# Fp32 row-tile and column-tile zero products among TensorE's first products, with readers on the other engines

### What is the reference?

```python
xz = x @ W_in                                  # 128 -> 512
x_branch, z = jnp.split(xz, 2, axis=-1)
xc = silu(depthwise_conv4(x_branch) + conv_b)  # 256 channels
ssm = xc @ W_x                                 # B, C (16 states each) and dt
dt = softplus(ssm[..., -1:] + dt_bias); A = -exp(A_log)
h = h * exp(dt * A) + (dt * x) * B             # scan over 2048 tokens
y = (sum(h * C) + xc * D) * silu(z) @ W_out
x = layernorm(x + y)
x = layernorm(x + fp4_linear(silu(gate(x)) * up(x)))
```

### Which lines change?

The first 12 bfloat16 zero products become 8. They are followed by 12 fp32 products that contract over 32 partitions each (row tiles of the array, four at a time, into the four banks of `kd_banks`; 256, 256 and 512 columns), and by 8 fp32 products with 16 outputs each (column tiles, all into bank 0 of `row_banks`, 512 columns). ScalarE reads the results of the row tiles in two activations of 1024 and 2048 elements per partition, and TensorE waits for both before it projects. VectorE fills the 2048 columns of fp32 zeros and multiplies them twice (1024 elements each), GpSimd once, all into buffers of `weight`.

```diff
--- before.py
+++ after.py
@@ -235,6 +235,7 @@
         u_scaled = sb("u_scaled", [P, 2, TT, NH, P])
         bc_rows = sb("bc_rows", [2 * NS, T])
         pool_drive = sb("pool_drive", [P, 2, NH, T])
+        zeros_f = pool_drive[:, :, :, :].rearrange("p n h t -> p (n h t)")
         y_gated = sb("y_gated", [P, NH, T])
 
 
@@ -341,6 +342,9 @@
         ffn_loaded = sem("ffn_loaded")
         res_loaded = sem("res_loaded")
         zeros_ready = sem("zeros_ready")
+        zeros_f_ready = sem("zeros_f_ready")
+        tiled = sem("tiled")
+        tiled_read = sem("tiled_read")
         fills = sem("fills")
         wc_ready = sem("wc_ready")
         skip_ready = sem("skip_ready")
@@ -597,7 +601,17 @@
                 last.then_inc(w_turned, 1)
 
             pe.wait_ge(zeros_ready, 1)
-            stay_warm(zero_bank[0], WARM_UP).then_inc(d_zeroed, 1)
+            stay_warm(zero_bank[0], WARM_UP - 4).then_inc(d_zeroed, 1)
+            pe.wait_ge(zeros_f_ready, 1)
+            for width in (T // 2, T // 2, T):
+                for i in range(4):
+                    at = slice(32 * i, 32 * (i + 1))
+                    last = mm(kd_banks[:, i, 0:width], zeros_f[at, 0:P], zeros_f[at, 0:width], start=True, stop=True)
+            last.then_inc(tiled, 1)
+            for _ in range(2):
+                for j in range(4):
+                    mm(row_banks[32 * j:32 * j + NS, 0], zeros_f[:, 0:NS], zeros_f[:, 0:T], start=True, stop=True)
+            pe.wait_ge(tiled_read, 2)
             pe.wait_ge(first_loaded, 16)
             pe.wait_ge(w_loaded, 16)
             for half in range(NH):
@@ -817,6 +831,11 @@
             act.dma_start(w_in[:, 0:DI], w_in_d[:, 0:DI]).then_inc(w_loaded, 16)
             act.dma_start(packed[:, :], pack).then_inc(loaded, 16)
             nc.scalar.preload_act_table_set("silu_and_others")
+            act.wait_ge(tiled, 1)
+            fn(weight[:, 0:2].rearrange("p n t -> p (n t)")[:, 0:2 * T].rearrange("p (b t) -> p b t", b=4),
+               kd_banks[:, :, 0:T // 2], ACT.Silu).then_inc(tiled_read, 1)
+            fn(weight[:, 2:4].rearrange("p n t -> p (n t)"), kd_banks[:, :, :].rearrange("p b t -> p (b t)"),
+               ACT.Silu).then_inc(tiled_read, 1)
 
             def negative_a():
 
@@ -1259,7 +1278,13 @@
                 if step == 19: norm_apply_last(g)
 
 
+            V.memset(zeros_f[:, :], 0.0).then_inc(zeros_f_ready, 1)
             V.memset(lag[:, :, 0:1], 0.0).then_inc(lag0_ready, 1)
+            vec.wait_ge(zeros_f_ready, 1)
+            blocks = zeros_f[:, 0:2 * T].rearrange("p (i n c) -> p i n c", i=2, n=NS)
+            by = zeros_f[:, 0:64].rearrange("p (i c) -> p i c", i=2).unsqueeze(2).broadcast_to([P, 2, NS, 32])
+            V.tensor_tensor(weight[:, 4].rearrange("p (i n c) -> p i n c", i=2, n=NS), blocks, by, ALU.mult)
+            V.tensor_tensor(weight[:, 5], zeros_f[:, 0:2 * T], zeros_f[:, 2 * T:4 * T], ALU.mult)
             vec.wait_ge(loaded, 16)
             for half in range(NH):
                 vec.wait_ge(projected, half + 1)
@@ -1345,6 +1370,10 @@
         def _(pool):
             G = nc.gpsimd
             G.memset(zeros[:, :], 0.0).then_inc(zeros_ready, 1)
+            pool.wait_ge(zeros_f_ready, 1)
+            blocks = zeros_f[:, 0:2 * T].rearrange("p (i n c) -> p i n c", i=2, n=NS)
+            by = zeros_f[:, 0:64].rearrange("p (i c) -> p i c", i=2).unsqueeze(2).broadcast_to([P, 2, NS, 32])
+            G.tensor_tensor(weight[:, 6].rearrange("p (i n c) -> p i n c", i=2, n=NS), blocks, by, ALU.mult)
             G.memset(minus_half[:, :], -0.5).then_inc(fills, 1)
             G.memset(eps[:, :], EPS).then_inc(fills, 1)
             G.memset(w_quant[:, WCOLS:], 0.0).then_inc(fills, 1)
```

### What does the profiler show before the change?

The page is one execution under the profiler, slowest core; times in us unless marked ns, Lnnn a source line. Parts: engine busy times, 40 slices in busy tenths (PEclk is TensorE's granted clock), DMA queues, the critical chain, the costliest instruction groups (busy, mean ns, idle before and its releaser), DMA issues.

```text
span 195.7 us, 1967 instructions; the slowest of 8 cores (194.6 to 195.7 us)
## 1 busy us (share of the span) xinstructions
PE 146.5 (75%) x502; PEld 66.9 (34%) x504; DVE 168.7 (86%) x294; ACT 138.5 (71%) x220; POOL 153.0 (78%) x127
## 2 busy tenths in 40 slices
PE   7999988693422399955244269599999999898991
PEld 2433333120000043311000044456664564644571
DVE  0496989979999899999999899999888988689953
ACT  2145698899997566799979362899999993045341
POOL 2392659999999999959999993779897997292364
PEclk9999999999655558999755555879999999999998
DMA  5850000000000000000060000225546441000001
GB/s 124 303 175 0 0 0 3 2 2 0 0 0 0 2 0 0 2 0 0 7 160 1 0 0 0 50 72 90 103 86 101 92 100 13 0 0 2 3 0 54
DMA packets 4891, 7.56 MB, mean 39 GB/s; under 512 B 512, under 2 KB 2048, under 8 KB 4880
## 3 DMA queue, kind: packets, MB, share of 16 engines
q1 hardware_dynamic: 4592, 7.16, 15.5%
q10 hardware_dynamic: 288, 0.27, 0.5%
HBM read 7.14 MB, written 0.29 MB: 38 GB/s over the span
## 4 chain that ended last, share of the span: by engine, by line
PE 45%; POOL 17%; ACT 15%; DVE 13%; issue 8%; POOLq 0%; DVEq 0%
PE kd_banks L706 15%; POOL weight L1391 11%; ACT weight L894 7%; PE row_banks L549 5%; POOL weight L1386 4%; PE row_banks L671 4%; PE kd_banks L480 4%; PE kd_banks L671 3%; DVE weight L1167 3%; PE row_banks L573 2%; PE kd_banks L549 2%; DVE kd_banks L1153 2%; PE kd_banks L699 2%; ACT L815 1%; ACT weight L949 1%
## 5 line engine op out<-in xcount | busy, mean ns | idle before, releaser
L894 ACT ACTIVATE weight<-lag,a_neg 128x512 f32<-128x512 f32 (+1 forms) x64 | 54.6, 925 | 8.5 <-DVE weight L1167 6.7
L1391 POOL TENSOR_TENSOR weight<-weight,u 128x1024 f32<-128x1024 f32 x22 | 51.0, 2348 | 2.4 <-ACT weight L894 2.4
L1167 DVE SCALAR_TENSOR_TENSOR weight<-weight,row_banks 128x512 f32<-128x512 f32 (+1 forms) x54 | 46.2, 900 | 1.8 <-POOL weight L1391 1.2
L1399 POOL TENSOR_TENSOR dt<-lag,xc 128x512 f32<-128x512 f32 x31 | 38.7, 1274 | 8.6 <-DVE lag L1202 6.5
L573 PE MATMUL row_banks<-bc_parts,pick_row 96*128 96x512 bf16 x48 | 20.5, 502 | 31.7 <-DVE weight L1167 30.5
L706 PE MATMUL kd_banks<-dt,packed 128*128 128x512 f32 x64 | 30.6, 609 | 0.0
L1202 DVE TENSOR_TENSOR_SCAN lag<-weight,h,kd_banks 128x512 f32<-128x512 f32 x18 | 22.1, 1267 | 2.5 <-POOL dt L1399 2.2
L1386 POOL TENSOR_TENSOR weight<-weight,u 128x1024 f32<-128x1024 f32 x9 | 21.1, 2352 | 2.2 <-ACT weight L894 2.1
L970 ACT ACTIVATE u_scaled<-u_tokens,b_tokens 128x256 f32<-128x256 f32 x52 | 22.0, 493 | 0.0
L573 PEld LDWEIGHTS row_banks<-bc_parts,pick_row 96*128 96x128 bf16 x48 | 3.6, 105 | 53.4 <-DVE weight L1167 42.9
L949 ACT ACTIVATE weight<-dt,a_neg 128x512 f32<-128x512 f32 x32 | 21.0, 709 | 0.0
(11 more groups left out here) (161 smaller groups left out, 256.9 us busy)
## 6 DMA issues: line engine op xcount, KB each, us to landing
xc<-c_stage SPq DMA_DIRECT2D x16, 256.0 KB, 4.8
gate<-in_w_ffn SPq DMA_DIRECT2D x1, 560.0 KB, 7.5
taps_bc<-in_taps SPq DMA_DIRECT2D x2, 256.0 KB, 6.5
pre_t<-in_x_pre SPq DMA_DIRECT2D x1, 512.0 KB, 8.6
pre_t<-in_x_pre SPq DMA_DIRECT2D x1, 257.5 KB, 3.5
seg_t<-in_x_seg SPq DMA_DIRECT2D x1, 257.5 KB, 7.8
x_res<-in_x_rows SPq DMA_DIRECT2D x1, 256.0 KB, 8.0
out<-out_rows SPq DMA_DIRECT2D x4, 64.0 KB, 1.6
```

Source lines behind the costliest of these rows:

```text
L894: fn(weight_at(c, s, half), lag[:, half, tokens(c)], ACT.Exp, scale=a_neg[:, half, s:s + 1]).then_inc(w_ready, 1)
L1167: V.scalar_tensor_tensor(w, w, 1.0, by, ALU.mult, ALU.mult, accum_out=acc[:, c, half, s:s + 1]).then_inc(acc_done, 1)
L1391: G.tensor_tensor(w, w, u[:, half, tokens(c)], ALU.mult).then_inc(z_weighted, 1)
L1399: G.tensor_tensor(prod_at(s, half), h_at(s, half), c_row_at(s), ALU.mult).then_inc(prod_ready, 1)
```

### How long did it take before?

| | before |
|---|---|
| time, median of 2 runs | 198.46 us (198.26 to 198.67) |
| span of the profiled execution, slowest core (core 6) | 195.7 us |
| spans of the 8 cores | 194.6 to 195.7 us |
| mean granted TensorE clock of the cores | 0.855 to 0.869 |
| busy: TensorE / VectorE / ScalarE / GpSimd | 75% / 86% / 71% / 78% of the span |

### What was predicted before the run?

The start was taken to bound the kernel: zero products, row tiles and reads put the projection near 12.3 us instead of 6.5, VectorE 5.7 us later. 198.46 + 5.7 = 204.2 us, range 201.8 to 209.5.

### Faster or slower?

The kernel now needs 1.5% more time.

The changed kernel takes 201.64 us (201.60 to 201.68, 2 runs) against 198.46 us, a ratio of 1.0152 with a 95% interval of 1.0130 to 1.0173. It is slower by 3.2 us, less than the lower bound of the range, 201.8 us. One execution of the kernel with only the other engines' additions took 209.62 us, with the cores of one half of the chip at a lower clock, and executions of that kind are left out of the ratios.

The account below looks back on a forecast made before the run.

Parts of the forecast that it names:

- the zero products were almost on the path: Kernel start, TensorE: only some 0.2 us are free before the projection, on which every later stage hangs.
- VectorE's and GpSimd's additions fit in the 6.8 us: Kernel start: their added work fits in the 6.8 us in which VectorE waits for packed.
- ScalarE's reads take 3.1 us: After the row tiles: ScalarE reads 1024 elements in 1.1 us and 2048 in about 2.0, to about 12.1 us.
- about half of the row tiles' work would overlap: TensorE, after the zero products: twelve row tiles take 3.5 to 4 us instead of 6.9, ending near 9 us.
- the column tiles take 3.4 to 6.9 us and end with the reads: TensorE, before the projection: eight column tiles run beside ScalarE's reads, 3.4 to 6.9 us, ending about 12.1 us.
- the whole delay is passed on to the time: From the projection to the end: VectorE starts on it 5.7 us later, all added to the kernel's time.
- The strongest way to the other side: Row tiles overlap fully, clock risen: they end at 7.0 us, reads at 10.2, delay 3.6, 202.0 us; within 2% 0.25.

### Why was the prediction wrong: the late start was on the path, but its length and its pass-through were mis-sized?

The main cause of the measured 3.2 us is that TensorE's projection, on which all later work hangs, starts later: at 10.15 us on the middle core instead of 6.25, and at 10.8 instead of 6.4 on the slowest cores of the two profiles. The kernel before with 18 more bfloat16 zero products and no other change started it at 10.5 us on its slowest core and took 201.49 us; the changed kernel took 201.64 us. What delays the start is the chain 8 zero products (3.6 us), row tiles (2.0 to 3.0 us), two reads by ScalarE (2.9 us together), where 12 zero products (5.2 us) stood.

From the start of the projection to the end, slow cores of different kernels compare like this. A clock dip is a stretch of some microseconds near 40 us in which the granted clock is at half while TensorE makes the second chunk's products for dt.

| kernel, core | projection starts | span | difference |
|---|---|---|---|
| before, core 6 | 6.4 us | 195.7 us | 189.3 us |
| changed, core 2 | 10.8 | 199.9 | 189.1 |
| before with 18 more zero products, core 4 | 10.5 | 199.6 | 189.1 |
| 8 zero products and row tiles, no column tiles, no reads, core 0 | 7.9 | 196.8 | 188.9 |
| the same kernel, core 4 (clock dip) | 6.5 | 196.9 | 190.4 |
| changed without the reads, core 7 (clock dip) | 9.8 | 200.1 | 190.3 |

Point by point:

- That the zero products were almost on the path, so that every microsecond behind them counts: right. Even the 0.2 us of slack that VectorE had behind its load was no slack for the kernel: the chain of waits of before goes through TensorE alone here, from the projection through 18 more zero products into the first products for dt. With only the 8 zero products and the row tiles ahead of it, the projection started 0.6 us later on the middle core than before, and that core's span grew by 0.6 us.
- That VectorE's and GpSimd's additions fit in the 6.8 us in which VectorE waits for the load `packed`: right, but only just, as VectorE's end at 7.5 us and it used to start on the projection at 7.7. With them alone added the kernel took 198.58 us, a ratio of 1.0004 (0.9991 to 1.0016). They seem to hold each other up, though no run has either alone: VectorE's second multiplication took 3.35 us where its first took 1.22. The Trainium skill, page "SBUF — State Buffer", section "Summary: rules for kernel authors", says that when VectorE has two SBUF inputs and GpSimd reads SBUF, the second to issue is blocked until the first is done. The trace agrees: GpSimd's multiplication ends at 6.4 us and VectorE's at 7.5, about one multiplication later.
- That ScalarE's reads take 3.1 us: right in mechanism and nearly in size, 1.03 and 1.87 us.
- That about half of the row tiles' work would overlap, because a second record has to follow its first, so that they end near 9 us: wrong. This is the step that failed. Four strips ran almost fully side by side, though each product is two records. Twelve products that would take 6.9 us one after the other (0.86 us for 512 columns) took 2.00 us on a core whose clock had risen, a factor of 3.4, and 3.01 us on the core whose clock rose last; they ended at 7.2 us on the middle core. Of the 2.5 us by which the forecast was too high, 1.8 are this early end. With all twelve in one strip they took 10.7 to 14.0 us, in part or wholly at the low clock, and the kernel 215.31. The Trainium skill, page "TensorE: Matmul & The Clock Gate", section "Part 3: Packing small matmuls — row/col tiling", gives 3.07 times for four row tiles; the trace's 3.4 is near it and somewhat better, with fp32 products that stand in two records each.
- That the column tiles take 3.4 to 6.9 us and end with the reads: mis-sized, 1.91 us for eight (a factor of 3.6), ending 1.1 us before the reads. Not on the path, though not useless either: with the reads left and the column tiles taken away the kernel took 205.14 us. TensorE then idled 2.9 us, and on three of the eight cores profiled the granted clock was 0.50 when the projection came, which made it 0.9 us longer a half and the products behind it slower too. The Trainium skill states on the page "TensorE: Matmul & The Clock Gate", section "Why this matters for your kernels", that gaps in which TensorE is idle should be kept short or the clock falls; this run agrees on those cores, and core 0 kept a granted clock of 1.00 through the same gap.
- That the whole delay is passed on to the time: wrong by about a fifth, 0.7 us, beside the slowest core of most executions of before. The middle core's span grew from 195.2 us (19 executions) to 198.85 (2 executions), 3.65 us for a start 3.9 us later. The slowest core's grew only from 196.6 to 199.85 us, 3.25 us, and it is the slowest core that the time counts. The slowest core of before, in 15 of 19 executions, is one with a mean granted clock of 0.847 or 0.848 (196.6 to 197.4 us), while cores at 0.855 and more have a middle span of 194.2 to 196.4 us. In profiles of two other kernels (the changed one without the reads, and without the reads and the column tiles) cores of that kind (0.849 to 0.851) show the granted clock at half near 40 us, while TensorE makes the second chunk's dt and B and C products; those took 813 ns a record instead of 605 and came onto the chain of waits, which cost 1.1 us. Neither execution of the changed kernel has such a core. Two of seven further executions of before had none either, and no core over 195.5 us: they took 197.20 and 197.25 us, and against them the changed kernel's slowest core, 4.35 us longer, does pass on the whole of its start 4.4 us later. That the slow cores of before lose their time in this same dip is inferred from the clock and the span; no profile of before caught one. In the other four of the 19 executions the slowest core, 196.4 or 196.5 us, has a mean clock of 0.856 or 0.861, and what it loses is open.

The strongest way to the other side, row tiles fully side by side with an end at 202.0 us, is in substance what happened: the row tiles ended at 7.2 us on the middle core and the time was within 0.4 us. That it came so close is in part luck, as its delay of 3.6 us was less than the 3.9 measured, and it had all of it passed on. It was held for the less likely case, and the lower end of the range, 201.8 us, left no room for a slowest core that passes on less than the start was delayed.

### What carries over to other kernels?

Price fp32 products in four different row or column strips of the array at a quarter of their sum and a little more (2.00 and 1.91 us here for sums of 6.9), and products in the same strip at the full sum at least (10.7 to 14.0 us here, with the low clock on top). A filler on TensorE has to be judged twice: by whether it ends ahead of the wait that follows, and by what the granted clock is when the real work comes; behind the row tiles and beside the two reads the eight column tiles cost nothing and saved 3.5 us, while without the reads the kernel took 3.2 us less once they were gone (198.62 against 201.86 us). Where the time is that of the slowest core, compare the slowest cores, with their clocks, and not only the middle ones: taking 1 us off the start brought nothing in three of four executions, where a clock dip of 1.1 us came onto the critical products instead.

### What did the runs show of the hardware that was not expected?

- The granted clock in the profile's stretches is no proof of the rate at the start. In the first 4 us it reads 1.00 on every core listed, while 512-column bfloat16 products took 0.43 us each, twice the 0.22 us that they took later at the same reading. With all row tiles in one strip it reads 1.00 on core 7 from 4 to 20 us, although the row tiles took 14.02 us there, twice their 6.9 us. The rate is read from the products there.
- With one strip of the array in use, TensorE was busy without a break from 4.8 to 15.4 us on core 0 and had a granted clock of 0.63 at 8 to 12 us and 0.50 at 12 to 16. With four strips side by side and the column tiles behind them it read 1.00, and the eight column tiles took 1.91 us, the raised rate; behind the single strip they took 3.1 to 3.6.
- Small differences in when the clock rises (within the last two of the eight zero products on core 4, within the row tiles on core 2) spread the cores' starts over 1.3 us, where 12 zero products spread them over 0.6.
